# Projections merged into the self-attention part of a decoder kernel, with split q and k fetched per head from SBUF

**Profiler page.** How to read it: one execution, slowest core, us unless ns; L and a number is a source line. 1 busy time by engine, 2 the same in 40 slices (tenths; PEclk the granted TensorE clock), 3 DMA queues, 4 the chain that set the end, 5 groups by cost and what they waited for, 6 DMA issues and landing times. The chain is left out here.

```text
span 645.1 us, 11599 instructions; the slowest of 8 cores (639.3 to 645.1 us)
## 1 busy us (share of the span) xinstructions
PE 535.5 (83%) x4310; PEld 450.3 (70%) x4310; DVE 509.5 (79%) x1631; ACT 300.2 (47%) x533; POOL 154.3 (24%) x156
## 2 busy tenths in 40 slices
PE   1680589999999999999867999587878996986968
PEld 0350468888788878888645987365876995886867
DVE  3650488888888988898667756899999999996970
ACT  1130487888788788888624342221530340241000
POOL 2331334333333333333025000000710330250000
PEclk9995699999999999999998878589888997997979
DMA  7252111221211211100049500000000000000000
GB/s 174 84 196 86 47 48 47 67 85 67 67 40 38 72 39 41 39 27 13 1 136 355 230 1 2 0 2 1 4 1 2 11 3 1 3 10 1 1 11 8
DMA packets 17864, 33.22 MB, mean 51 GB/s; under 512 B 3472, under 2 KB 11408, under 8 KB 17424
## 3 DMA queue, kind: packets, MB, share of 16 engines
q1 hardware_dynamic: 17808, 32.48, 15.3%
HBM read 27.24 MB, written 5.24 MB: 50 GB/s over the span
## 5 line engine op out<-in xcount | busy, mean ns | idle before, releaser
L412 PE MATMUL b_ps_s<-g_trig_r,b_uv 128*128 128x512 f32 x384 | 113.7, 405 | 6.4 <-DMA g_ks<-k_s 6.4
L533 DVE CUSTOM_DVE_ANT_0 b_sx<-b_ps_s,b_odd 128x512 f32<-128x512 f32 x128 | 83.2, 687 | 36.1 <-ACT b_odd L476 27.1
L493 ACT CAST b_pT<-b_ps_t 128x512 fp32r<-128x512 f32 x128 | 68.9, 591 | 31.4 <-PE b_ps_t L423 31.1
L566 DVE TENSOR_TENSOR b_pT<-b_ps_t,b_pT 128x512 fp32r<-128x512 f32 x128 | 81.8, 680 | 1.7 <-ACT b_pT L493 1.7
L1618 POOL TENSOR_TENSOR f_wd<-g_room,f_wd 128x512 f32<-128x512 f32 x24 | 38.5, 1644 | 179.0 <-ACT f_wd L1488 179.0
L412 PEld LDWEIGHTS b_ps_s<-g_trig_r,b_uv 128*128 128x128 f32 x384 | 68.3, 191 | 17.9 <-DMA g_ks<-k_s 6.7
L484 ACT ACTIVATE b_probs<-b_sx,b_nmax 128x1024 f32<-128x1024 f32 x64 | 73.9, 1155 | 12.6 <-DVE b_nmax L537 12.2
L435 PE MATMUL b_ps_o<-b_pT,g_vr 128*128 128x512 f32 x256 | 71.1, 403 | 1.9 <-DVE b_pT L566 1.6
L423 PE MATMUL b_ps_t<-g_ident,b_probs 128*128 128x128 f32 x512 | 66.7, 273 | 4.1 <-ACT b_probs L484 4.1
L423 PEld LDWEIGHTS b_ps_t<-g_ident,b_probs 128*128 128x128 f32 x512 | 59.1, 140 | 14.9 <-ACT b_probs L484 7.5
L1398 PE MATMUL f_ps_h<-g_xrT,g_dn 128*128 128x128 f32 x512 | 60.7, 281 | 6.0 <-ACT g_room L1480 6.0
(11 more groups left out here) (219 smaller groups left out, 872.2 us busy)
## 6 DMA issues: line engine op xcount, KB each, us to landing
g_ks<-k_s SPq DMA_DIRECT2D x16, 256.0 KB
g_dn<-in_f_dnT_dram SPq DMA_DIRECT2D x1, 4096.0 KB, 23.4
g_up<-in_f_up_dram SPq DMA_DIRECT2D x1, 4096.0 KB, 32.8
k_s<-a_parts SPq DMA_DIRECT2D x8, 256.0 KB
g_qv<-qv_s SPq DMA_DIRECT2D x32, 64.0 KB
g_qu<-qu_s SPq DMA_DIRECT2D x32, 64.0 KB
d_pT<-in_f_wqT_dram SPq DMA_DIRECT2D x1, 2048.0 KB, 10.8
a_x<-in_x_dram SPq DMA_DIRECT2D x4, 256.0 KB, 6.0
```

Of the source, the lines that this page charges most:

```text
L412: nc.tensor.matmul(ps_s[:, s % 2, w, :], uv[:, u, pu, w, q], trig_r[:, pt, w, :], start=(n == 0), stop=False)
L493: nc.scalar.copy(pT[:, h % 2, 0, 4 * g:4 * g + 4, i * P:(i + 1) * P], ps_t[:, g, :].rearrange("p (j n) -> p j n", j=4)).then_inc(hi_done, 1)
L533: nc.vector.tensor_tensor_reduce(out=sx[:, s % 2, n * PAIRS:(n + 1) * PAIRS], in0=ps_s[:, s % 2, 0, :], in1=odd[:, s % 2, :], scale=1.0, s ...
L566: nc.vector.tensor_tensor(pT[:, h % 2, 1, at[0], at[1]], ps_t[:, g, :].rearrange("p (j n) -> p j n", j=4), pT[:, h % 2, 0, at[0], at[1]].b ...
```

**Old kernel.**

| what | before |
|---|---|
| time, median of 3 runs | 647.29 us (646.58 to 662.46) |
| the profiled execution: own time, span of its slowest core | 646.85 us, 645.1 us |
| PE busy, share of the span | 535.5 us, 83% |
| DVE busy, share of the span | 509.5 us, 79% |
| ACT busy, share of the span | 300.2 us, 47% |
| POOL busy, share of the span | 154.3 us, 24% |
| chain that ended last: DVE, PE | 29%, 4% |
| moved by DMA | 33.22 MB, mean 51 GB/s |

**Task.**

```python
def _L0_attn_ref(x, Wq, bq, Wk, bk, Wv, bv, Wpos, Wout, bout, u_bias, v_bias, ln_gamma, ln_beta):
    ...
    xn = (x - mu) * jax.lax.rsqrt(var + 1e-05) * ln_gamma + ln_beta
    pos_emb = rel_pos_encoding(t, d, x.dtype)
    q = (xn @ Wq.T + bq).reshape(b, t, h, dh)
    k = (xn @ Wk.T + bk).reshape(b, t, h, dh)
    v = (xn @ Wv.T + bv).reshape(b, t, h, dh)
    p = (pos_emb @ Wpos.T).reshape(2 * t - 1, h, dh)
    content_score = jnp.einsum('bthd,bshd->bhts', q + u_bias, k)
    pos_score = jnp.einsum('bthd,phd->bhtp', q + v_bias, p)
    pos_score = _rel_shift(pos_score)
    score = (content_score + pos_score) / math.sqrt(dh)
    attn = jax.nn.softmax(score, axis=-1)
    ctx = jnp.einsum('bhts,bshd->bthd', attn, v).reshape(b, t, d)
    return ctx @ Wout.T + bout
x = x + _L0_attn_ref(_layernorm(x, axis=-1), ...)
x = x + _L0_xattn_ref(_layernorm(x, axis=-1), ctx_1024, mask_BxS2_bk0, ...)
x = x + _L0_ffn_ref(_layernorm(x, axis=-1), ...)
```

**Modification.** The two parts become one. x is read in two halves; the transposes, the units and v use the PSUM banks of the attention's scores, transposes and products. The units are ordered so that the four of the first eight heads come first. The split parts of q and k stay in SBUF, in buffers that later parts use, and a head's rows are copied from there, SBUF to SBUF, one DMA for each of four copies (16 partitions each): 5 and 8 issues a head in place of 3 and 3. The split Wpos still goes through DRAM. The units of the other eight heads are interleaved with the first products, and v follows them; v is split straight from PSUM and its bias is added to the context at the end of each group of four heads. The scores of the first head wait for all units and all of v. The constants of cross-attention, whose room holds split k until then, are loaded together behind the last head's rows.

```diff
-def project_qkv(nc, a, ident, vr, qu_s, qv_s, k_s, wp_s, heads, trig_k, trig_in, trig_r, load_trig, load_uv, load_qk):
-
+def self_attention(nc, a, ident, trig_q, trig_r, vr, wp_s, heads, unit_parts, qv_in, qk_in, load_uv, load_qk, ctx_all, prefetch):
...
+        with ExitStack() as lent:
+            def over(name, shape, dt=F32):
+                return lent.enter_context(nc.sbuf_tensor(name, shape, dt))
+
+
+            xt = over("a_x", [P, NT, D])
+            wp_f = over("a_wp", [P, KC, D])
+            wp_parts = over("a_wp_parts", [P, 2, KC, D], F32R)
+            trig_k = over("a_trig_k", [P, 2, PAIRS])
+            over("a_rest", [P, 2 * NT * NQ - (NT + 3 * KC) * D - 2 * PAIRS])
+            xnT = over("a_xnT", [P, KC, T])
+            pair = over("a_pair", [P, 2, KC, PAIRS])
+            w_sb = over("a_w", [P, 3, KC, D])
         pT = sb("b_pT", [P, 2, 2, NT, NQ], F32R)
         cT = sb("b_cT", [P, 2, NQ])
         ctx_sum = sb("b_ctx_sum", [P, QTILES * HG, DH])
...
+        QU, QV, KSUM, KDIF = range(4)
+        XG, XH = 4, 2
+        UNITS = [(w, c) for c in range(KC) for w in (QV, QU, KSUM, KDIF)]
+        NU = len(UNITS)
...
+        def unit_bank(n):
+            return ps_s[:, n % 4 // 2, n % 2, :]
+
+        def value_bank(i):
+            return (ps_t[:, 0, 0:D], ps_t[:, 1, 0:D], ps_o[:, 0:D])[i % VP]
+
+        def heads_of(v):
+            return v.rearrange("p (h d) -> p h d", d=DH)
 
         odd_ready = sem("b_odd_ready")
         odd_copied = sem("b_odd_copied")
...
         STEPS = H * QTILES
         CHUNKS = NQ // QT
-        DMAS = 3 * 16
+        UV_DMAS, QK_DMAS = 5 * 16, 8 * 16
...
 
-            load_uv(sp, 1)
-            load_qk(sp, 1)
+            def load_x(g):
+                tiles = slice(g * NT // XG, (g + 1) * NT // XG)
+                sp.dma_start(xt[:, tiles, :], xf[:, tiles, :]).then_inc(x_in[g], 16)
+
+            w_rows = a["attn_w"].rearrange("w (c p) n -> p w c n", p=P)
+            load_x(0)
+            load_x(1)
+            sp.dma_start(eps[:, :], a["eps_norms"]).then_inc(eps_in, 16)
+            sp.dma_start(ident[:, :], a["ident"]).then_inc(ident_in, 16)
+            load_x(2)
+            load_x(3)
+            with nc.allow_non_contiguous_dma(reason="short per-channel vectors"):
+                sp.dma_start(vec[:, :, :], a["attn_vecs"].rearrange("v (c p) -> p v c", p=P)).then_inc(vec_in, 16)
+            sp.dma_start(w_sb[:, 0:2], w_rows[:, 0:2]).then_inc(wqk_in, 16)
+            sp.dma_start(wp_f[:, :, :], a["attn_wpos"].rearrange("(c p) n -> p c n", p=P)).then_inc(wp_in, 16)
+            sp.dma_start(trig_k[:, :, :], a["trig_k"]).then_inc(tk_in, 16)
+            sp.dma_start(trig_q[:, :, :], a["trig_q"]).then_inc(tq_in, 16)
+            sp.dma_start(w_sb[:, 2], w_rows[:, 2]).then_inc(wv_in, 16)
+            sp.dma_start(bv_b[:, :], a["attn_bv"]).then_inc(bv_in, 16)
+
+            sp.wait_ge(wp_low, 1)
+            for part in range(2):
+                for c in range(KC):
+                    sp.dma_start(wp_s[c * HC:(c + 1) * HC, part], wp_parts[:, part, c, :].bitcast(F32)).then_inc(wp_stored, 16)
+            sp.wait_ge(wp_stored, 2 * KC * 16)
+            for h in range(2):
+                sp.wait_ge(low_ready, 1)
+                load_uv(sp, h)
+                sp.wait_ge(low_ready, 4)
+                load_qk(sp, h)
             for h in range(2, H + 1):
+                if h == HC:
+
+                    sp.wait_ge(low_ready, NU)
                 if h < H:
 
                     sp.wait_ge(a_ready, (h - 1) * CHUNKS)
@@ -378,8 +245,11 @@
 
                     sp.wait_ge(even_ready, (h - 2) * QTILES)
                     load_qk(sp, h - 1)
-                if h >= 5:
-                    prefetch(sp, slice(2 * (h - 5), 2 * (h - 4)))
+
+            for u in range(2):
+                sp.wait_ge(qv_in[u], H // 2 * UV_DMAS)
+                sp.wait_ge(qk_in[u], H // 2 * QK_DMAS)
+            prefetch(sp)
 
...
                                              cT[:, g % 2, i * P:(i + 1) * P], ident[:, :])
                 mm.then_inc(back_ready, 1)
 
-            for n in range(CHUNKS):
-                sc_chunk(n)
+            def x_transposes(half):
+                for c in range(KC):
+                    if half:
+                        pe.wait_ge((xn_even, xn_odd)[c], 1)
+                    for i in range(4 * half, 4 * half + 4):
+                        if c == 0:
+                            pe.wait_ge(z_ready, i + 1)
+                        mm = nc.tensor.transpose(ps_t[:, c, i % 4 * P:(i % 4 + 1) * P], xt[:, i, c * P:(c + 1) * P], ident[:, :])
+                    mm.then_inc(xt_ready, 1)
+
+            def unit(n):
+                w, c = UNITS[n]
+                if n >= 4:
+
+                    pe.wait_ge(low_ready, n - 3)
+                if w >= KSUM:
+                    pe.wait_ge(wk_halved, 1)
+                    pe.wait_ge(pair_ready, (w - KSUM + 1) * KC)
+                for k in range(KC):
+                    mm = nc.tensor.matmul(unit_bank(n), w_sb[:, 0 if w < KSUM else 1, k, c * P:(c + 1) * P],
+                                          xnT[:, k, 0:NQ] if w < KSUM else pair[:, w - KSUM, k, :], start=(k == 0), stop=(k == KC - 1))
+                mm.then_inc(proj_ready, 1)
+
+            def values(i):
+                if i >= VP:
+
+                    pe.wait_ge(v_low, i - VP + 1)
+                for k in range(KC):
+                    mm = nc.tensor.matmul(value_bank(i), xnT[:, k, i * P:(i + 1) * P], w_sb[:, 2, k, :],
+                                          start=(k == 0), stop=(k == KC - 1))
+                mm.then_inc(vproj_ready, 1)
+
+            pe.wait_ge(ident_in, 16)
+            x_transposes(0)
+            pe.wait_ge(wqk_in, 16)
+            pe.wait_ge(xn_even, 1)
+            pe.wait_ge(xn_odd, 1)
+            unit(0)
+            x_transposes(1)
+            for n in range(1, 6):
+                unit(n)
+            pe.wait_ge(zeros, len(heads))
+            sc_chunk(0)
+            unit(6)
+            sc_chunk(1)
+            unit(7)
+
+            pe.wait_ge(wv_in, 16)
+            for i in range(NT):
+                values(i)
+
+            pe.wait_ge(low_ready, NU)
+            pe.wait_ge(trig_low, 1)
+            pe.wait_ge(v_low, NT)
             backs = 0
             for s in range(ITERS):
                 if s < STEPS:
@@ -506,8 +428,52 @@
                     act.wait_ge(back_ready, g - 1)
                 nc.scalar.copy(cT[rows, g % 2, :], ps_o[rows, :]).then_inc(cT_copied, 1)
 
-            for n in range(CHUNKS):
...
-                uv_highs(n)
+            def deviation(half):
+                tiles = slice(4 * half, 4 * half + 4)
+                act.wait_ge(var_ready, half + 1)
+                nc.scalar.activation(sd[:, tiles], mv[:, tiles, 1], ACT.Sqrt, bias=eps[:, 0:1], scale=1.0 + EPS).then_inc(sd_ready, 1)
+
+            def xn_odds(half):
+                act.wait_ge(xt_ready, 2 * half + 2)
+                nc.scalar.activation(xnT[:, 1, half * HALF:(half + 1) * HALF], ps_t[:, 1, :], ACT.Identity,
+                                     bias=vec[:, 5, 1:2], scale=vec[:, 4, 1:2]).then_inc(xn_odd, 1)
+
+            def unit_high(n):
+                w, c = UNITS[n]
+                act.wait_ge(proj_ready, n + 1)
+                nc.scalar.activation(unit_parts(n)[:, 0, :], unit_bank(n), ACT.Identity,
+                                     bias=bias[:, w, c:c + 1]).then_inc(high_ready, 1)
+
+            def value_high(i):
+                act.wait_ge(vproj_ready, i + 1)
+                nc.scalar.copy(vr[:, i, :, 0, :], heads_of(value_bank(i))).then_inc(v_high, 1)
+
+            act.wait_ge(eps_in, 16)
+
+            nc.scalar.activation(spare[:, :], eps[:, 0:1], ACT.Sqrt)
+            deviation(0)
+            act.wait_ge(vec_in, 16)
+            xn_odds(0)
+            deviation(1)
+
+            nc.scalar.activation(spare[:, :], eps[:, 0:1], ACT.Exp)
+            act.wait_ge(wqk_in, 16)
+            nc.scalar.activation(w_sb[:, 1], w_sb[:, 1], ACT.Copy, scale=0.5).then_inc(wk_halved, 1)
+            act.wait_ge(wp_in, 16)
+            nc.scalar.copy(wp_parts[:, 0], wp_f[:, :, :]).then_inc(wp_high, 1)
+            act.wait_ge(bias_ready, 3)
+            unit_high(0)
+            xn_odds(1)
+            for n in range(1, 6):
+                unit_high(n)
+            uv_highs(0)
+            unit_high(6)
+            unit_high(7)
+            uv_highs(1)
+            for i in range(NT):
+                value_high(i)
+            act.wait_ge(wp_stored, 2 * KC * 16)
+            act.wait_ge(trig_low, 1)
             for s in range(ITERS):
                 if s < STEPS:
                     copy_odd(s)
...
                                         rinv[:, :].rearrange("p (i h) -> p i h", h=HG).unsqueeze(3).to_broadcast([P, QTILES, HG, DH]),
-                                        ALU.mult).then_inc(ctx_ready, 1)
+                                        ALU.mult).then_inc(scaled, 1)
```

(256 more changed lines are left out.)

5 lines of the change are left out of this document (2 added, 3 removed).

**Outcome.** The edit saved 3.9% of the run time.

The changed kernel takes 626.43 us (median of 5 runs, 619.46 to 655.84) where the kernel before takes 647.29: the ratio is 0.961, 95% interval 0.955 to 0.967. A second series gave 625.0 against 646.96, ratio 0.964 (0.958 to 0.971). The profiled execution took 619.46 us, the fastest of the five; its span is 617.7.

What follows compares the result with a forecast made beforehand. The prediction held that the order of stages, not an engine, bounds the kernel where the change acts, with TensorE the limit afterwards. 22 + 7 = 29 us less and 1 added took 647.3 to 619 us, range 609 to 630.

Steps and rivals of the forecast that it cites:

- The 22.1 us between the end of v and the first score: Between 48.56 and 70.65, engines wait for split q and k stores, program part end and loads back; claimed to go.
- The end of v: Last copy of v, before the first score: claimed to move from 48.6 to about 41, worth 7 us.
- both terms: Before the first score: 22 us of waiting removed plus 7 us from v ending earlier, 29 us less in sum.
- The steady heads: Heads after the start, limited by TensorE at 15.0 us per head: claimed to stay as they are.
- 13 small copies a head: SyncE's queue per head: 7 more DMA issues, about 4 us in a period of 15.0 us, claimed hidden.
- way to the other side: Steady heads: 13 transfers at 1.4 us take 18.2 us per head, costing 45 us, ending at 664; slower had chance 0.04.
- The bias add: At four group ends of the heads: about 1 us together, claimed mostly hidden.
- the later constants: Constants loaded in the last two heads: claimed hidden, with no time added.
- The size, 619 us: Whole kernel: 647.3 - 29 + 1 gives 619 us, range 609 to 630; faster had chance 0.91.

**Why the prediction was right.**

The cause of the gain is one date: the first score matmul comes at 42.7 us in place of 68.7 (mean of the eight cores), as q and k no longer go through DRAM and the first head's products stand among the projection units; the heads behind it take what they took, 257.5 us against 257.9.

- **The 22.1 us between the end of v and the first score go.** That was forecast as the time in which engines wait for stores to drain, a part to end and loads to come back. Measured on the slowest core, 0.25 us of it is left. It takes both halves of the change. With SBUF copies kept and the order alone undone the first score came at 50.5 us; with q and k through DRAM and the order kept, at 54.2; with both undone, at 56.7. Undoing the DRAM part alone cost the whole gain: 653.02 us, 1.007 of before, since the heads too slowed from 257.5 to 275.4 us. In this program the copies from SBUF wait only for the first units' parts, while the stores' issues and their drain stand ahead of the loads.
- **The end of v moves from 48.6 to about 41, worth 7 us.** It came at 42.14, worth 6.4. The sum of both terms was 29 us, measured 28.3.
- **The steady heads stay as they are, and 13 small copies a head are hidden.** They are: a copy of 64 KB landed in 2.4 us (median), and TensorE was busy 69.17 of 70 us at full clock, 69.64 before. The forecast's way to the other side was that these copies, at 1.4 us each, do not pass in a head's 15.0 us and cost 45 us; that is refuted by this, and the 1.4 us was taken from no row. What it pointed at, an issue held for 8.03 us before, came with the first heads' loads from DRAM, which moved 44 GB/s with 0.13 of the DMA engines busy; in the steady heads two such loads took 1.21 us to issue. The Trainium skill, "DMA: Bandwidth & Descriptors", section "Why a DMA increments its semaphore by 16 and not by 1", says that a DMA is spread over the largest number of engines up to 16 that divides the slowest dimension of both sides; a leading 2 gives 2 of 16, or 0.125, and the stores' leading 8 gives 0.5. The trace agrees, with 0.13 and 0.52.
- **The bias add and the later constants are hidden.** Each of the four adds took 0.42 us, 1.7 together where the forecast had about 1, and the last constant was issued at 267.8, 31.6 us ahead of the first work of cross-attention at 299.4.
- **The size, 619 us.** The profiled execution took 619.46, but it is the fastest of five; the medians are 626.43 and 625.0. What the forecast left out is the granted clock behind the heads. In a run of 628.51 us, cross-attention took 130.7 to 131.5 us at a mean clock of 0.69 to 0.72 on cores 2, 3, 6 and 7 and 123.6 to 124.1 at 0.81 or 0.82 on the other four, where before the change all eight cores took 123.0 to 124.6 at 0.81 to 0.83. These means mix levels: from 404 to 416 us core 2 stood at 0.81 and core 0, on the same die, at 1.00. The slowest core sets the time, so in that run some 7 us of the 28 were given back there. With the first copies in reverse order, two cores again took 130.8 and 131.3 us at 0.69. That the other executions of the changed kernel lost their time in the same place is not shown by a trace. Why some pairs of cores get less is open.

How the gain divides: with DRAM and the old order back, the first score still came 12.0 us before that of before (mean of the cores; 14.3 on the slowest core). Two things are left in it, which the trace of the slowest core separates: v ended 9.7 us earlier (weights in two loads, x in halves, v split from PSUM), and the gap behind v was 4.6 us shorter (17.5 for 22.1). The other 14.0 us come with SBUF copies and order together. That the first of these is due to the front is argued from the trace; none of its parts was run alone.

Open is what brings a granted clock of 0.81 to the heads. With q and k through DRAM and the order of the change kept (653.02 us, and 647.52 with the reload in pieces), all eight cores of the profiled runs showed 0.50 in a wait of 10 to 13 us in the middle of the units, 1.00 for a few us behind it, 0.81 from about 48 to 206 us, and 1.00 behind that. No such stretch stood over the heads with an 18.4 us wait there and no stores of q and k (0.99 to 1.00, though on another chip), nor with these stores and the products behind v (0.96 to 0.98, with one wait of 7.57 us in it), nor with stores and a wait of 13.59 or 10.43 us behind v (the kernel before, and the one with both halves undone: 0.98 to 0.99). So stores and a wait among the units stand together where it came; that the two together bring it is not shown. The Trainium skill, "TensorE: Matmul & The Clock Gate", Part 1, states a clock of 13/16, or 81.2%, that a limit on peak current sets for a whole die, and advises to count on it for sustained dense matmuls on all cores. 0.81 agrees with that level. The rest differs here, and the measurement decides: the same heads on all eight cores ran at 0.99 to 1.00 in the changed kernel, and cores 2 and 0 of one die stood at 0.81 and 1.00 in the same stretch.
